# Three-layer attention on one core: scale and residual on GpSimd, masks added in 64-row tiles

## The diff under test

The scaling by the reciprocal sum and the residual add go from VectorE to GpSimd. ScalarE first copies the product with wo from PSUM to SBUF ("evacuate"). The epsilon of the normalization goes from GpSimd to VectorE. The ring has three banks instead of two and PV one instead of two; PV is one task per unit, with four buffers of probabilities instead of three. Each mask is added by four matmuls that use 64 rows of the array each, on 256 columns; for that, the mask is also loaded transposed, GpSimd converts that copy, and transfers write copies with the two halves of the partitions swapped. wo runs as four matmuls of 32 columns, and the transposition of the maxima as two matmuls of 32 and 16 columns. The loads of x come group by group; the first group's query stack is transferred from ScalarE's queue. All planned times are new (their tables, `MOVED` with 104 entries, are left out here).

```diff
-PROBS, MAXIMA = 3, 3
+PROBS, MAXIMA = 4, 3
-BK_S, BK_T, BK_PV, BK_RING, RING = 0, 2, 4, 6, 2
+BK_S, BK_T, BK_PV, BK_RING, RING = 0, 2, 4, 5, 3
...
+                elif stage in ("swap turned", "swap masks"):
+                    own, landed = (mkq, swapped_kq) if stage == "swap turned" else (mqk, swapped_qk)
...
+                    for a in range(2):
+                        sp.dma_start(own[64 * a:64 * a + 64, 1, GB * g:GB * g + GB, :],
+                                     own[64 - 64 * a:128 - 64 * a, 0, GB * g:GB * g + GB, :]).then_inc(landed, 16)
...
+            def masks(first, own, u):
+                for other in range(2):
+                    for a in range(2):
+                        k = (a + other) % 2
+                        mm(ps[:, first + a, :].rearrange("p (i t) -> p i t", i=4)[:, :, 64 * k:64 * k + 64],
+                           own[64 * a:64 * a + 64, other, u, :],
+                           identb[64 * a:64 * a + 64, 64 * a:64 * a + 64].unsqueeze(1).to_broadcast([64, 4, 64]),
+                           start=other == 0, stop=False, tile_position=(64 * a, 0), skip_group_check=True)
...
                     if b == 0 and h == 0:
-                        pe.wait_ge(masks_ready, g + 1)
+                        pe.wait_ge(turned_masks, g + 1)
+                        pe.wait_ge(swapped_kq, 32 * (g + 1))
...
-                    for a in range(2):
-                        mm(ps[:, BK_S + a, :].rearrange("p (i k) -> p i k", i=4), identb[:, :],
-                           mqk[:, u, :].unsqueeze(1).to_broadcast([128, 4, S]), start=True, stop=False, skip_group_check=True)
+                    masks(BK_S, mkq, u)
...
-            def values(n):
+            def values(u):
...
-                pe.wait_ge(exp_done, n + 1)
+                pe.wait_ge(exp_done, 2 * u + 2)
...
-                    if u >= 2:
-                        pe.wait_ge(turn_done, u - 1)
+                if u >= 1:
+                    pe.wait_ge(turn_done, u)
...
                     pe.wait_ge(back_done, n + 1)
-                    mm(bank(stage, n)[:, 0:D], onT[:, n % 2, :], w[:, layer * WL + WO:layer * WL + WO + D],
-                       start=True, stop=True).then_inc(ring_ready, 1)
+                    for c in range(4):
+                        last = mm(bank(stage, n)[32 * c:32 * c + 32, 0:D], onT[:, n % 2, 32 * c:32 * c + 32],
+                                  w[:, layer * WL + WO:layer * WL + WO + D], start=True, stop=True,
+                                  tile_position=(0, 32 * c), skip_group_check=True)
+                    last.then_inc(ring_ready, 1)
...
+                elif stage == "evacuate":
+                    g, b = n // GB, n % GB
+                    act.wait_ge(ring_ready, ready("wo", n))
+                    if g >= 2 and b == 0:
+                        act.wait_ge(norm_done, normalized("normalize", g - 2))
+                    nc.scalar.activation(rsum[:, g % 2, b, :], bank("wo", n)[:, 0:D], ACT.Copy).then_inc(act_freed, 1)
...
-                elif stage == "residual":
-                    g, b = n // GB, n % GB
-                    dve.wait_ge(ring_ready, ready("wo", n))
...
+                elif stage == "turned mask":
+                    own = slice(GB * g, GB * g + GB)
+                    pool.wait_ge(ld_mkq[g], 16)
+                    gp.tensor_scalar(mkq[:, 0, own, :], mkq_in[:, own, :], 0.0, NEG, ALU.is_equal, ALU.mult).then_inc(turned_masks, 1)
...
+                elif stage == "scale":
+                    pool.wait_ge(rec_done, n + 1)
+                    if n >= 2:
+                        pool.wait_ge(back_done, n - 1)
+                    gp.tensor_tensor(onorm[:, n % 2, :].rearrange("p (n h d) -> p h n d", h=2, d=DK),
+                                     turned[:, n % 2, :].rearrange("p (h n e) -> p h n e", h=2, e=16)[:, :, :, 0:DK],
+                                     rec[:, n % 2, :].rearrange("p (h n) -> p h n", h=2).unsqueeze(3).to_broadcast([128, 2, 8, DK]),
+                                     ALU.mult).then_inc(scale_done, 1)
+                elif stage == "residual":
+                    g, b = n // GB, n % GB
+                    pool.wait_ge(act_freed, nth("ACT", ACT_FREES, ("evacuate", n)))
+                    if b == 0:
+                        pool.wait_ge(res_done, residual_ready(g))
+                    gp.tensor_tensor(rsum[:, g % 2, b, :], rsum[:, g % 2, b, :], res[:, GB * (g % NG) + b, :], ALU.add).then_inc(resid_done, 1)
```

More of the change, by code:

```diff
@@ L38 @@
 R_BOSA, R_G, R_B, R_BO, ROWS = 0, 1, 5, 9, 12
-BK_S, BK_T, BK_PV, BK_RING, RING = 0, 2, 4, 6, 2
+BK_S, BK_T, BK_PV, BK_RING, RING = 0, 2, 4, 5, 3
+TRANSFERS = {"K": ("K stack", "K mask"), "Q": ("Q stack", "Q fixed")}
 LEAD = 6
@@ L48 @@
 PE_STAGES = {
[L49 to L53, removed]
-ACT_STAGES = {
-    "exp": ("half", 0.59), "max rows": ("unit", -2.91),
[3 rows of a table removed]
@@ L59 @@
-DVE_STAGES = {
[L60 to L64, removed]
+    "S": ("half", -4.99), "T": ("half", 0), "PV": ("unit", 2.1),
@@ new lines @@
+    "max transpose": ("unit", -2.01), "wo": ("unit", 4.18),
+    "K": ("group", -16.95), "A": ("group", -18.47), "X": ("group", -12.9), "Q": ("group", -11.43), "V": ("group", -10.12),
+    "FX": ("group", -18.07), "H0": ("group", -17.27), "H1": ("group", -16.69), "H2": ("group", -17.76), "H3": ("group", -16.28),
+    "F2a": ("group", -14.35), "F2b": ("group", -16.39)}
+ACT_STAGES = {
+    "Q stack 0": ("group", -4.85), "Q stack 1": ("group", -5.12), "Q stack 2": ("group", -8.64),
+    "Q stack 3": ("group", -5.65), "Q stack 4": ("group", -7.3), "Q stack 5": ("group", -6.92),
+    "exp": ("half", 1.74), "max rows": ("unit", -0.37), "evacuate": ("unit", 5.85),
[3 rows of a table added]
@@ new lines @@
+DVE_STAGES = {
+    "query mask": ("group", -19.8),
+    "maximum": ("half", -5.33), "turn": ("unit", 1.75), "reciprocal": ("unit", 2.33), "turn back": ("unit", 3.14),
+    "statistics": ("unit", 4.78), "aggregate": ("unit", 5.4), "epsilon": ("group", 11.64), "normalize": ("group", 11.91), "last rows": ("group", 12.32),
+    "K rest": ("group", -15.71), "Q full": ("group", -11.94), "Q rest": ("group", -11.08),
+    "F sum": ("group", -16.58), "F statistics": ("group", -14.63), "F epsilon": ("group", -15.65), "F normalize": ("group", -14.01)}
@@ L65 @@
 POOL_STAGES = {
-    "max parts": ("unit", -5.25), "deviation": ("group", 9.81), "gain": ("group", 11.56), "offset": ("group", 13.47),
-    "K part 2": ("group", -15.69), "Q rest": ("group", -13.51), "Q part 2": ("group", -12.3),
-    "F deviation": ("group", -17.82), "F gain": ("group", -17.07), "F offset": ("group", -13.09)}
+    "turned mask": ("group", -13.78), "blank": ("group", -39.2), "ones": ("group", -33.3), "zeros": ("group", -50.44), "stack ones": ("group", -145.07), "residual rows": ("group", -0.73),
@@ L69 @@
+    "max parts": ("unit", -4.46), "scale": ("unit", 1.76), "residual": ("unit", 3.66), "deviation": ("group", 10.62), "gain": ("group", 12.73), "offset": ("group", 16.52),
+    "K part 2": ("group", -13.48), "Q rest": ("group", -10.78), "Q part 2": ("group", -9.6),
+    "F deviation": ("group", -14.82), "F gain": ("group", -10.62), "F offset": ("group", -7.14)}
 SP_STAGES = {
-    "max stack": ("unit", -3.89), "store": ("group", 17.35), "K mask": ("group", -17.51), "Q fixed": ("group", -12.99),
[4 rows of a table removed]
@@ L75 @@
-ONCE = {
[L76 to L84, removed]
@@ L86 @@
-MOVED = {("DVE", "Q full", 0): -16}
+    "turned load": ("group", -13.33), "swap turned": ("group", -5.98), "swap masks": ("group", -1.98), "x load": ("group", -25.63), "mask load": ("group", -19.51), "residual load": ("group", -2.09), "context load": ("group", -19.14),
+    "max stack": ("unit", -0.72), "store": ("group", 87.03), "K mask": ("group", -8.1), "Q fixed": ("group", -8.72),
[4 rows of a table added]
+ONCE = {
+    "DVE": {"identity": -61.52, "key mask": 6.55, "bias row 0": -2.69, "bias row 1": 10.74, "bias row 2": 3.23},
+    "POOL": {"exponent": -56.02, "offsets": 15.88},
+    "PE": {"bias row 0": -1.24, "bias row 1": 11.18, "bias row 2": 2.61},
+    "SP": {"rows": -45.97, "keys": 5.06, "weights": -2.11}}
@@ new lines @@
+MOVED = {
[5 rows of a table added]
+    ("PE", "max transpose", 0): -1.97, ("ACT", "A", 2): -1.36, ("ACT", "A", 3): 9.31, ("ACT", "H0", 10): 65.28, ("ACT", "H1", 11): 74.6,
[4 rows of a table added]
+    ("ACT", "V", 8): 60.26, ("ACT", "V", 10): 73.3, ("ACT", "X", 11): 78.65, ("ACT", "evacuate", 1): 7.8, ("DVE", "F epsilon", 8): 49.5,
+    ("DVE", "F epsilon", 9): 57.64, ("DVE", "F epsilon", 10): 65.66, ("DVE", "F epsilon", 11): 74.62, ("DVE", "F normalize", 11): 75.51,
+    ("DVE", "F statistics", 11): 74.17, ("DVE", "F sum", 8): 48.94, ("DVE", "F sum", 9): 57.17, ("DVE", "F sum", 10): 65.14,
+    ("DVE", "F sum", 11): 73.42, ("DVE", "K rest", 10): 66.57, ("DVE", "Q full", 1): -2.84, ("DVE", "Q full", 2): 3.56, ("DVE", "Q rest", 8): 53.4,
```

(171 more changed lines are left out.)

99 lines of the change are left out of this document (40 added, 59 removed), and 28 rows, old and new, of tables (ACT_STAGES, MOVED, SP_STAGES).

## The computation

```python
def _mha(q_in, kv_in, mask, wq, bq, wk, bk, wv, bv, wo, bo):
    ...
    scores = jnp.einsum('bhqd,bhkd->bhqk', q, k) / jnp.sqrt(jnp.asarray(D_K, q.dtype))
    scores = jnp.where(mask == 0, jnp.asarray(-1000000000.0, scores.dtype), scores)
    attn = jax.nn.softmax(scores, axis=-1)
    out = jnp.einsum('bhqk,bhkd->bhqd', attn, v)
    out = out.transpose(0, 2, 1, 3).reshape(B, Sq, D_MODEL)
    return _linear(out, wo, bo)
t2 = _mha(tgt, tgt, tgt_mask, ...)
x = _layernorm(tgt + t2, ln1_g, ln1_b)
t2 = _mha(x, enc_output, src_mask, ...)
x = _layernorm(x + t2, ln2_g, ln2_b)
t2 = _linear(jax.nn.relu(_linear(x, ffn_w1, ffn_b1)), ffn_w2, ffn_b2)
x = _layernorm(x + t2, ln3_g, ln3_b)
# then: softmax attention on ctx with 16 heads, wo, + x, layernorm
```

## Where the time went without the edit

| | before |
|---|---|
| time, median of 3 runs | 342.25 us (340.59 to 345.8) |
| profiled execution, its own time | 341.21 us |
| its span | 339.4 us |
| TensorE matmul busy | 271.6 us (80%) |
| VectorE busy | 259.5 us (76%) |
| ScalarE busy | 162.9 us (48%) |
| GpSimd busy | 156.9 us (46%) |
| chain that ended last | PE 47%, DVE 35%, issue 10%, ACT 4% |

### One profiled run, no edit

The page is one execution under the profiler, slowest core; times in us unless marked ns, Lnnn a source line. Parts: engine busy times, 40 slices in busy tenths (PEclk is TensorE's granted clock), DMA queues, the critical chain, the costliest instruction groups (busy, mean ns, idle before and its releaser), DMA issues.

```text
span 339.4 us, 9534 instructions
## 1 busy us (share of the span) xinstructions
PE 271.6 (80%) x3718; PEld 158.9 (47%) x3718; DVE 259.5 (76%) x580; ACT 162.9 (48%) x237; POOL 156.9 (46%) x309
## 2 busy tenths in 40 slices
PE   2727797889999999988889789888968979676780
PEld 0403244345455445555556554655745555544450
DVE  4426447978778879899985885877598586999965
ACT  1403144344455446574665456355546635554560
POOL 9418265264536236454371545257165334725341
PEclk9958789999999999997999899979999995999997
DMA  7499656013433043232420231122023012310111
GB/s 225 132 249 273 125 154 212 21 52 94 121 97 91 19 116 82 58 97 60 115 76 15 71 96 37 46 68 77 17 80 104 19 51 66 88 53 5 36 35 31
DMA packets 32516, 29.40 MB, mean 87 GB/s; under 512 B 5528, under 2 KB 31320, under 8 KB 32216
## 3 DMA queue, kind: packets, MB, share of 16 engines
q1 hardware_dynamic: 32184, 28.46, 30.8%
q10 hardware_dynamic: 288, 0.33, 0.4%
HBM read 8.20 MB, written 1.05 MB: 27 GB/s over the span
## 4 chain that ended last, share of the span: by engine, by line
PE 47%; DVE 35%; issue 10%; ACT 4%; POOL 1%; DMA 1%; SPq 0%; POOLq 0%; DVEq 0%; ACTq 0%
DVE negm L624 14%; PE ps L427 8%; PE ps L389 6%; PE ps L488 5%; PE ps L512 4%; PE ps L410 4%; DVE norm L597 4%; PE ps L385 4%; PE ps L406 4%; PE ps L482 4%; DVE turned L628 3%; DVE onorm L635 3%; PE ps L507 3%; PE ps L453 2%; DVE onT L643 2%
## 5 line engine op out<-in xcount | busy, mean ns | idle before, releaser
L528 ACT ACTIVATE probs<-ps 128x1024 f32<-128x1024 f32 x96 | 98.1, 1021 | 85.5 <-PE ps L410 85.5
L624 DVE TENSOR_REDUCE negm<-ps 128x8 f32<-128x1024 f32 x96 | 116.0, 1208 | 14.6 <-PE ps L389 13.1
L427 PE MATMUL ps<-probs,vst 128*32 128x128 f32 x1536 | 63.4, 284 | 0.0
L389 PE MATMUL ps<-kst,qst 64*128 64x128 bf16 x768 | 39.7, 225 | 13.0 <-DVE negm L624 12.9
L756 POOL CAST nparts<-negm 128x16 bf16<-128x16 f32 x48 | 10.6, 221 | 75.2 <-DVE negm L624 75.2
L427 PEld LDWEIGHTS ps<-probs,vst 128*32 128x32 f32 x1536 | 36.9, 111 | 10.6 <-issue 0.8
L389 PEld LDWEIGHTS ps<-kst,qst 64*128 64x128 bf16 x768 | 22.7, 97 | 40.4 <-issue 23.5
L410 PE MATMUL ps<-qst,kst 64*128 64x128 bf16 x768 | 38.9, 222 | 1.8 <-ACT probs L528 1.3
L410 PEld LDWEIGHTS ps<-qst,kst 64*128 64x128 bf16 x768 | 23.9, 96 | 25.2 <-issue 21.4
L385 PE MATMUL ps<-mqk,identb 128*128 128x512 bf16 x64 | 20.7, 406 | 15.1 <-issue 8.3
L628 DVE STREAM_TRANSPOSE turned<-ps 128x256 f32<-128x256 f32 x48 | 21.4, 445 | 10.5 <-PE ps L427 9.8
(11 more groups left out here) (80 smaller groups left out, 442.6 us busy)
## 6 DMA issues: line engine op xcount, KB each, us to landing
kst<-partK SPq DMA_DIRECT2D x72, 128.0 KB
qst<-partQ SPq DMA_DIRECT2D x72, 128.0 KB
norm<-in_mask_qk SPq DMA_DIRECT2D x4, 256.0 KB, 5.3
res<-in_x_tok SPq DMA_DIRECT2D x4, 256.0 KB, 4.0
w<-in_weights SPq DMA_DIRECT2D x1, 1024.0 KB, 10.0
ct<-in_ctx_t SPq DMA_DIRECT2D x4, 256.0 KB, 3.9
hid<-in_mask_k SPq DMA_DIRECT2D x1, 1024.0 KB, 5.5
out<-fin SPq DMA_DIRECT2D x4, 256.0 KB, 2.4
```

The source lines that it names most:

```text
L389: last = mm(ps[:, BK_S + a, i * S:(i + 1) * S], q[64 * a:64 * a + 64, 4 * h + i, tok], k[64 * a:64 * a + 64, 4 * h + i, tok], start=not ma ...
L427: last = mm(ps[32 * c:32 * c + 32, BK_PV + u % 2, h * S:(h + 1) * S], vst[g % STACKS][:, 2 * b + h, 128 * odd + 32 * c:128 * odd + 32 * c ...
L528: nc.scalar.activation(probs[:, n % PROBS, :, :, :].rearrange("p a i q -> p (a i q)"), ps[:, BK_T:BK_T + 2, :].rearrange("p a e -> p (a e) ...
L624: v.tensor_reduce(negm[:, u % MAXIMA, :, 4 * h:4 * h + 4], ps[:, BK_S:BK_S + 2, :].rearrange("p a (i k) -> p a i k", i=4), AX.X, ALU.max, ...
```

## Measured

The kernel now needs 12.6% less time.

The changed kernel takes 301.75 us (median of 4 runs, 298.0 to 303.52) where the kernel before took 343.38 us beside it: a ratio of 0.8735, 95% interval 0.8593 to 0.8877. That is 41.6 us less; 24 us had been forecast, and the time lies just under the stated range of 302 to 337 us.

A forecast was written before the change was run, and what follows sets the result against it. TensorE was taken to bound the first layer, VectorE the second, and dependent steps between engines the end with the feed-forward part. 342 - 15 - 5 - 5 - 3 + 4 = 318 us, 302 to 337 us in 8 of 10 cases.

The forecast's parts named there:

- Masks, forecast 15 us: On TensorE's path in the first layer: four 256-column matmuls need 0.27 us instead of 0.53 for 64 pairs, saving 15 us.
- Scale and residual off VectorE, forecast 10 us: VectorE loses 0.62 us a unit: about 5 us over some 8 units where it is full, 5 over the other 24.
- Ring and value products, forecast 3 us: Three ring banks and the combined value products take away waits, perhaps 3 us.
- Losses, forecast 4 us: Chains through GpSimd and ScalarE, with at least 48 us more GpSimd work, lose 2 us; first scores awaiting the mask, 2.
- the way to 350 us through a late GpSimd: In-order GpSimd delays each unit's normalization about 1 us, eating the first layer's gain; slower by over 2% got 0.07.

## Afterwards

### Why the direction was right and the size wrong

The main cause of the 41.6 us is the scale's move from VectorE to GpSimd within the new order of tasks. Four kernels in the new order, all with the residual on VectorE, separate it from the work taken off TensorE:

| TensorE's work | scale on VectorE | scale on GpSimd |
|---|---|---|
| as before (full-array masks, value products by halves, wo and the transposition of the maxima as one matmul each) | 334.89 us (334.5) | 318.64 us |
| cut, as in the change | 324.12 us | 299.9 us |

The scale's move makes 15.9 us in the upper row and 24.2 in the lower, the cut in TensorE's work 10.4 and 18.7. What is left, order, ring and loads, takes the kernel from 343.19 to 334.89 us. The scale's move in the old order was not run.

- **Masks, forecast 15 us.** Right in size, and mostly in place: with full-array masks put back the changed kernel takes 316.05 us, 15.9 us more, and in the profiled executions 13.4 of 19.1 us came by the start of group 4, ahead of which all the masks lie. A mask's part of TensorE's path fell from 0.53 to 0.23 us.
- **Scale and residual off VectorE, forecast 10 us.** This step failed: it took 0.34 + 0.28 us a unit from the operations' lengths, and weighted them by how full VectorE was. Length was not what counted: two extra statistics of 0.28 us a unit on VectorE cost 5.4 us, and the residual put back alone cost 0.8 us (299.9 us). The scale made nearly all of it: with both put back the kernel took 324.1 us, 24.2 us above the residual alone. The scale put back alone was not run.
- **Why the scale.** On VectorE it has two operands in SBUF, and 17 of the 48 scales were held until an operation of GpSimd ended, up to 1.31 us instead of 0.29, 12.3 us in all, with the row maxima queued behind. The Trainium skill, SBUF — State Buffer, section "Who interferes with whom", says that a VectorE instruction with two SBUF inputs contends with a GpSimd instruction that reads SBUF. The trace agrees: each held scale ended 0.14 to 0.16 us after a two-operand operation of 128x512 on GpSimd, while 17 row maxima, which read PSUM alone, began beside such operations and took 1.21 to 1.23 us, where all 96 took 1.18 to 1.23. The residual, with one operand in PSUM, never took more than 0.29 us. The cost follows the holds: they begin at 100 us, when GpSimd has its gains and offsets to do. In groups 1 and 2, ahead of that, scale and residual on VectorE took 24.7 and 19.5 us, the residual alone 24.3 and 19.2; in groups 4 and 5 together it was 40.4 against 34.9.
- **Where the 24 us lie.** The two profiled executions lie 23.2 us apart. TensorE was idle 15.0 us longer: it waited 26.9 us for row maxima instead of 11.5. And it was busy 8.2 us longer with the same 4182 matmuls, 243.5 us at a mean granted clock of 0.896 against 235.3 at 0.960. In group 3, at a clock of 1.00 (2.4 GHz) in both, it was busy 17.9 and 17.5 us; in group 4, at 0.92 against 1.00, 16.9 and 15.3. How much of the longer busy time lay on the critical path was not told apart. Nor was a plan of the order made for the scale on VectorE: it stood straight behind the reciprocal, and another place might be held less.
- **What this was not.** In the kernel before, the scale's mean was 343 ns against a median of 292, so holds made only 2.4 us there. In the new order with the scale still on VectorE and TensorE's work as before they made 10.8 us. So they are for the larger part what the new order would have brought on had the scale stayed, which is part of why that order gives 8.7 us with the scale on VectorE and 22 without.
- **Ring and value products, forecast 3 us.** Too small: a third ring bank, at the cost of one for the value products, takes the old kernel to 336.6 us, 4.0 us less, and value products by halves cost the changed one 9.8 us. The gains overlap and don't add up.
- **Losses, forecast 4 us.** The first maximum did come 2.3 us later. No further loss showed: GpSimd went from 157 to 198 us of busy time, 41 us where at least 48 were expected (two operations of 0.49 us a unit give 47). Its scale took 405 ns and its residual 454. The statistics waited for GpSimd 3.6 us in all, so the way to 350 us through a late GpSimd didn't come about.

### What to carry to other kernels

Before weighing an operation's move by its mean length, compare mean and median: here the gap was time held by another engine, and that depends on what the other engine does at that moment. The gap in the trace before, 2.4 us in all, showed the kind of cost and not its size. Of the two operations moved here, the one with two SBUF operands paid, and the one that reads PSUM did not. Undo the parts of a large change one at a time and together: here one move was worth as much as or more than its whole busy time (16 to 24 us for 16.4), its companion next to nothing.

### What was not expected of the hardware

Four mask matmuls of 64 rows and 256 columns held TensorE's path 0.23 us, less than half of the 0.53 us of two with 128 rows and 512 columns. The Trainium skill, TensorEngine Tiling (Array Packing), section "Key Properties", says that different tiles can load weights and multiply in parallel; the trace agrees, with 0.39 us of records for the four against 0.59 us for the two.

One task of 32 value matmuls held the path 0.90 us (median) where the kernel before had two tasks of 16 with 0.57 us each; split in two again, the whole group took 64.6 us instead of 53.9. The Trainium skill, TensorEngine Tiling (Array Packing), section "Key Properties", says that changing the tiling mode drains TensorE. The trace with the split tasks fits that: a task of 16 held the path 0.46 us ahead of wo's 32-column matmuls (median of 41) and 0.58 us ahead of matmuls over all 128 columns (median of 24). So would the shorter masks, which now stand in 64 rows as the scores behind them do, but no run here changed the modes alone.
